# Reordered instruction lists of three engines in the projection and attention part of a cross-attention plus mixture-of-experts kernel

### What is the reference?

```python
# per batch element: x (100, 512), context (361, 512), 32 heads of 16
q = layernorm(x) @ Wq.T
k, v = split(context @ [Wk; Wv].T)          # interleaved
q, k = rmsnorm(q), rmsnorm(k)               # per head
x = x + softmax(q @ k.T / 4) @ v
h = layernorm(x)
p = softmax(h @ gate_w.T)                   # 16 experts, the best 6 are kept
x = x + sum_e p[e] * (silu(h @ w_gate[e].T) * (h @ w_up[e].T)) @ w_down[e].T
```

### What was edited?

The order of calls in three engines' lists is changed. No instruction is added or left out; one evacuation (the query's second half) goes from ScalarE to VectorE.

```diff
 ScalarE:
             key_weights_hi(1)
+            squares(1)
             value_weights_hi(0)
-            squares(1)
-            value_weights_hi(1)
             rsqrt_guess(1)
             squares(2)
+            value_weights_hi(1)
+            squares(3)
             evacuate(0, 0)
+            query_hi()
             evacuate(0, 1)
-            squares(3)
-            query_hi()
+            copy_v(0)
+            evacuate(1, 0)
             rsqrt_guess(2)
-            evacuate(1, 0)
-            evacuate(1, 1)
-            copy_v(0)
             exps(0)
+            split_hi(0)
             copy_v(1)
             exps(1)
+            exps(2)
+            copy_v(2)
             evacuate(2, 1)
-            split_hi(0)
-            exps(2)
             exps(3)
-            copy_v(2)
+            exps(4)
             evacuate(3, 1)
-            for s in range(4, STEPS):
+            for s in range(5, STEPS):
 VectorE:
             newton_steps(0)
+            key_weights_lo(1)
             normed(0)
             key_parts(0)
-            key_weights_lo(1)
+            sums(1)
             value_weights_lo(0)
-            sums(1)
-            sums(2)
             newton_steps(1)
             normed(1)
             value_weights_lo(1)
             query_lo()
+            sums(2)
             sums(3)
+            evacuate(1, 1)
             newton_steps(2)
             normed(2)
+            normed(3)
             key_parts(2)
-            normed(3)
             key_parts(3)
             evacuate(2, 0)
             evacuate(3, 0)
 TensorE:
             project_v(1, range(KT // 2))
-            project_v(2, range(1))
             project_v(0, range(KT // 2, KT))
             stack_transposes(1)
-            project_v(1, range(KT // 2, KT))
+            project_v(2, range(1))
             pe.wait_ge(consts, CONSTS_V)
             scores(0)
+            project_v(1, range(KT // 2, KT))
             project_v(2, range(1, 2))
-            stack_transposes(2)
             scores(1)
+            project_v(2, range(2, 3))
             values(0)
             scores(2)
-            stack_transposes(3)
+            project_v(2, range(3, KT))
             values(1)
             scores(3)
-            project_v(2, range(2, KT))
+            stack_transposes(2)
+            values(2)
+            stack_transposes(3)
             scores(4)
-            for s in range(2, STEPS):
+            scores(5)
+            for s in range(3, STEPS):
```

### What does the profiler show before the change?

One profiled execution on the slowest core, in us unless ns is written; L12 is line 12 of the kernel. 1 busy time (PEld: TensorE's weight loads), 2 busy tenths in 40 slices (PEclk: granted clock), 3 DMA queues, 4 the chain that ended last, 5 costly groups with the idle time before them and its releaser, 6 DMA issues.

```text
span 152.0 us, 2357 instructions; the slowest of 8 cores (150.1 to 152.0 us)
## 1 busy us (share of the span) xinstructions
PE 139.4 (92%) x917; PEld 96.6 (64%) x917; DVE 123.2 (81%) x160; ACT 99.0 (65%) x101; POOL 1.5 (1%) x16
## 2 busy tenths in 40 slices
PE   0989979977899799999999999999999999999992
PEld 0426367646567377777777777777777777777781
DVE  0454967897998889999999989898998989898341
ACT  3045068477999589994949679494959769480210
POOL 2000000000000100000000000000000000000000
PEclk9999999999999999999999999999999999999999
DMA  5999999999300999999999999999999999100001
GB/s 131 211 298 257 348 393 323 306 336 328 140 4 13 334 297 302 306 325 351 321 358 351 338 356 336 330 369 332 347 343 354 341 326 392 71 0 0 0 0 54
DMA packets 6277, 39.23 MB, mean 258 GB/s; under 512 B 692, under 2 KB 892, under 8 KB 2044
## 3 DMA queue, kind: packets, MB, share of 16 engines
q1 hardware_dynamic: 6268, 39.10, 77.0%
HBM read 38.90 MB, written 0.20 MB: 257 GB/s over the span
## 4 chain that ended last, share of the span: by engine, by line
PE 68%; DMA 10%; DVE 8%; ACT 5%; issue 4%; SPq 2%; ACTq 0%
PE g_bank L951 20%; PE u_bank L951 20%; PE y_bank L972 18%; DMA w_v<-in_w_qv 10%; PE at_bank L962 2%; PE acc_bank L860 2%; PE s_bank L841 1%; ACT probs L424 1%; ACT w_hi L382 1%; SPq L311 1%; PE lg_bank L1001 1%; DVE ms L550 1%; PE g_bank L1001 1%; DVE kn L575 1%; DVE wv_lo L636 1%
## 5 line engine op out<-in xcount | busy, mean ns | idle before, releaser
L540 DVE TENSOR_TENSOR w_lo<-raw,w_hi 128x2048 fp32r<-128x2048 f32 x33 | 74.5, 2283 | 0.1
L382 ACT ACTIVATE w_hi<-raw 128x2048 fp32r<-128x2048 f32 x31 | 57.3, 1913 | 0.0
L510 ACT ACTIVATE a_hi<-at_bank 128x400 fp32r<-128x400 f32 x11 | 5.6, 505 | 25.1 <-PE at_bank L962 25.1
L972 PE MATMUL y_bank<-w_hi,a_hi 128*100 128x512 f32 x40 | 15.8, 395 | 0.0
L972 PE MATMUL y_bank<-w_hi,a_lo 128*100 128x512 f32 x40 | 15.7, 393 | 0.0
L972 PE MATMUL y_bank<-w_lo,a_hi 128*100 128x512 f32 x40 | 15.7, 392 | 0.0
L951 PE MATMUL u_bank<-w_hi,h_hi 128*100 128x512 f32 x44 | 14.4, 408 | 0.0
L951 PE MATMUL g_bank<-w_hi,h_hi 128*100 128x512 f32 x44 | 13.9, 396 | 0.3 <-ACT h_hi L493 0.3
L951 PE MATMUL g_bank<-w_lo,h_hi 128*100 128x512 f32 x44 | 13.8, 394 | 0.0
L951 PE MATMUL g_bank<-w_hi,h_lo 128*100 128x512 f32 x44 | 13.7, 393 | 0.0
L951 PE MATMUL u_bank<-w_lo,h_hi 128*100 128x512 f32 x44 | 13.7, 392 | 0.0
(11 more groups left out here) (143 smaller groups left out, 188.3 us busy)
## 6 DMA issues: line engine op xcount, KB each, us to landing
raw<-in_w_moe SPq DMA_DIRECT2D x33, 1024.0 KB, 15.3
ck<-in_ck SPq DMA_DIRECT2D x4, 448.0 KB, 7.7
w_q<-in_w_qv SPq DMA_DIRECT2D x2, 512.0 KB, 11.8
w_v<-in_w_qv SPq DMA_DIRECT2D x2, 512.0 KB, 16.0
head_sb<-in_head SPq DMA_DIRECT2D x1, 352.0 KB, 3.3
out<-x SPq DMA_DIRECT2D x2, 100.0 KB
```

The lines of the kernel that those rows point to most:

```text
L382: nc.scalar.activation(part(u, 0)[:, :, :], raw[raw_index(u)][:, :, :], ACT.Copy).then_inc(hi_made, 1)
L510: nc.scalar.activation(a_parts[j % 2][0][:, :, :].rearrange("p k t -> p (k t)"), at_bank[:, j % 2, 0:FT * N], ACT.Copy).then_inc(a_hi_made, 1)
L540: nc.vector.tensor_tensor(part(u, 1)[:, :, :], raw[raw_index(u)][:, :, :], part(u, 0)[:, :, :].bitcast(F32), ALU.subtract).then_inc(lo_mad ...
L972: last = nc.tensor.matmul(y_bank[0:N, :], a_parts[j % 2][a][:, f, :], part(u, b)[:, f, :], start=(j == 0 and f == 0 and n == 0), stop=(j = ...
```

### How fast was the old version?

| | us |
|---|---|
| median of 3 runs (153.37 to 170.18) | 154.0 |
| the profiled execution's own time | 153.84 |
| its span | 152.0 |
| TensorE busy | 139.4 (92%) |
| VectorE busy | 123.2 (81%) |
| ScalarE busy | 99.0 (65%) |
| first matmul of an expert starts | 52.73 |
| V projection (L801): starts of two matmuls in a row | 32.63, 32.86 |
| longest waits of TensorE from 10 to 58 us: key weights' lo | 1.0 |
| the same, evacuation of keys by VectorE | 0.8 |

### What was expected?

VectorE was taken to bound the feed-forward start: TensorE's 5.5 us from 32.0, evacuation to about 38.1 and 9.0 us of splits put first outputs at 47.1 against 47.29, about 0.2 us gained: 153.8 us, range 153.0 to 154.7.

### What happened to the run time?

New time over old: 1.0231, so slower.

The changed kernel took 156.67 to 157.64 us in four executions where the kernel before took 153.37 and 154.0 us in two on the same chip: the ratio is 1.0231, with a 95% interval of 1.0164 to 1.0298. (Both medians, 163.8 and 161.58 us, contain disturbed runs, which the ratio leaves out.) The forecast was 153.8 us within 153.0 to 154.7, so the kernel is slower where no change was forecast; whether by more than 2% the interval leaves open.

The account below looks back on a forecast made before the run.

Parts of the forecast that it names:

- VectorE's splits of the expert weights cap what the first outputs can gain: Before the feed-forward part: VectorE idles only 0.39 us there, so first outputs gain at most that plus the last evacuation's gain.
- The query's sum 2 us sooner: Query norm: the sum of the query's squares starts at about 20.0 instead of 22.17, no longer behind the value weights.
- the last norm at about 32.0: Ahead of attention: with both norms in a row, the last is done at about 32.0 instead of 34.33.
- step 1's scores then: Start of attention: step 1's scores follow the last norm at about 32.0, not at 34.79.
- the first scores 3 us sooner: Start of attention: the first scores start about 3 us sooner.
- The exps end about 1.7 us sooner, which nobody uses: End of attention: the exps end about 1.7 us sooner, with no gain for the feed-forward part after it.
- TensorE's own length: Feed-forward part after attention: its time is set by TensorE's own work, so exps ending sooner gain nothing.
- ScalarE's early weight split as the way to slower: A 1.9 us split delays second V copy, values and transposes; evacuation slips over 1 us: 155.2 us; slower had chance 0.03.
- where 37.5 was forecast: Third key tile: 5.5 us of TensorE work from 32.0 starts VectorE's last evacuation at about 37.5, before at 37.30.
- The sum: Up to the first outputs: evacuation ends about 38.1, 9.0 us of splits give 47.1 against 47.29, about 0.2 us gained.

Follow-up runs that it names:

- the second measurement: The changed kernel run again later without an edit, against the kernel before on the same chip: ratio 1.0211 (1.015 to 1.0273).

### Why was the prediction wrong?

**Main cause.** The kernel became slower because TensorE now stands idle for about 1.5 us in two places, ahead of step 3's value products and ahead of the second layer norm's transposes, and behind such a gap it is mostly granted half its clock (1.2 instead of 2.4 GHz) for some microseconds. In the slowest core's trace the first 32 matmuls of the expert part, most of them at half clock, took 9.61 instead of 6.44 us. With both gaps filled by dummy matmuls the ratio to the kernel before fell from 1.0211 and 1.0231 (two measurements of the changed kernel) to 1.0050, and in the trace no core was at half clock from 36 to 60 us. With ScalarE's last evacuation put back ahead of the fifth exps, exps(4), and 13 instead of 8 dummy matmuls ahead of the second layer norm's transposes it fell to 1.0083. In the kernel before, the second gap alone, widened from 0.78 to 1.64 us by leaving out four dummy matmuls, gave 1.0178. Contention with the earlier weight transfers is ruled out as the main cause: they start as early in the kernel with both gaps filled (420 GB/s from 48 to 52 us on core 3, 385 in the changed kernel).

Point by point:

- *VectorE's splits of the expert weights cap what the first outputs can gain at about 0.4 us; 0.2 us were forecast.* The cap held on the core that was read: the outputs came at 46.90 instead of 47.29 us, 0.39 us sooner.
- *The query's sum 2 us sooner, the last norm at about 32.0, step 1's scores then, the first scores 3 us sooner.* Held: 19.99, 31.69 and 31.75 us; the first scores came 3.2 us sooner. The first expert matmul came 0.40 us sooner.
- *"The exps end about 1.7 us sooner, which nobody uses, as the feed-forward part after it is TensorE's own length."* This is the step that failed. The 1.7 us came exactly so, but they are not neutral: the eight dummy matmuls, which only keep TensorE busy, sit at a fixed place behind attention, so ending sooner doubled the idle time behind them, from 0.78 to 1.54 us. And TensorE's own length was taken at the clock of the trace before, as if the change could not touch it: its first 32 matmuls of the feed-forward part took 9.61 instead of 6.44 us. The clock was no term of the sum and no rival, and the first gap, 1.55 us ahead of step 3's value products, was not in the walk through the lists either. The trace before had what a rival needed: the gap of 0.78 us and the dummy matmuls ahead of it.
- *ScalarE's early weight split as the way to slower, through a late second V copy and an evacuation over 1 us later (155.2 us).* Not it: TensorE had no wait from step 1's scores at 31.75 us up to the last transposes, and VectorE's last evacuation started at 37.38 us, where 37.5 was forecast. ScalarE did hold up TensorE, but through another item of its list, the last evacuation behind the fifth exps, and the harm was done by the clock and not by the length of the wait.
- *The sum rested on core 3.* It was read as the kernel's usual behaviour because it was slowest. On that core the value weights landed late (ScalarE waited 4.4 us for them, and at most 3.1 us on the six typical cores), which pushed VectorE's chain back by 1.2 us. On six of the other seven cores the last VectorE evacuation came 21.2 us after the query's product started, and the changed list takes 22.3 us: there the change is 1.1 us worse up to the splits and 0.6 us up to the first expert matmul (36.1 us on four cores before, 36.7 us now), hidden in this reading by the late transfer. That fits a part of the 0.5 to 0.8% that stay when the clock is repaired, but no run isolates it. So that a gain was seen at all where one was forecast (0.2 us for the first outputs, 0.39 measured) is luck: it belongs to the one core whose value weights were latest.

The Trainium skill, in "TensorE: Matmul & The Clock Gate", section "What's actually happening", says that the array's default is the throttled clock and that activity releases it, at 1.2 and 2.4 GHz. The granted clocks of 0.5 and 1.0 here agree with the two levels.

### What carries over to other kernels?

When work ahead of a wait is made shorter, write down what TensorE does in the time that is won: a gap that grows can cost more than the change gains, and a fixed number of dummy matmuls ahead of a wait must be sized anew with each reordering. Here 0.5 to 0.95 us of idle time did no harm on any core in the runs shown, and 1.54 to 1.65 us cost up to 3 us, though not on every core. Length is no safe guide alone: a wait of 1.45 us with 13 dummy matmuls close behind it let no core's clock fall. And read the stretch on a second and third core before a sum is built on the slowest one, as its lateness may come from a transfer and not from the list.

### What did the runs show of the hardware?

- A gap of about 1.5 us was enough to bring the half clock, but not always. Ahead of the second layer norm's transposes, with only the first gap filled, three of eight cores fell behind 1.54 or 1.55 us and five did not; in the kernel before with four dummy matmuls fewer, seven of eight fell behind 1.64 or 1.65 us. In the attention steps six or seven of eight fell behind 1.55 us each time. In the changed kernel with the last evacuation put back ahead of the fifth exps and 13 dummy matmuls, TensorE waited 1.44 or 1.45 us for the first outputs, and none fell. How long they stayed differed as well: core 2 of the changed kernel from 41 to 44 us, core 0 in the second measurement from 41 to 51 us, both in the attention steps' matmuls, and core 3 of the changed kernel from about 53 to 59 us with TensorE busy throughout on 512-column matmuls from 56 us on.
- A third value of the granted clock, 0.81, appears in every trace of the experiments, in the projections, on all eight cores, from about 16 to 20 us on, and again in the expert part, from 62 to 67 us on. (With only the first gap filled, cores 6 and 7 did not have it the second time, while cores 4 and 5 of their die did.) In the changed kernel with the evacuation put back it held until 30 to 33 us; in the kernel before with four dummy matmuls fewer, cores 0 to 3 were back at 1.0 by 26 us and the others at 31 to 33 us, with TensorE at work all the while. In the traces of the first measurement, before and changed, no core showed it. Core 5 of the changed kernel with the evacuation put back:

```profile
20.00:28.00 8.00, 8.00 (x44) 6.52 (x43) 6.36 (x13) 6.56 (x9) 0.00 (x0) 0.81 1.01 342
28.00:36.00 8.00, 8.00 (x77) 5.38 (x77) 6.92 (x17) 5.80 (x8) 0.00 (x0) 0.88 0.99 339
```

The Trainium skill, in "TensorE: Matmul & The Clock Gate", section "Seeing it yourself", describes a peak-current limiter that takes a whole die to 13/16 of the clock when three or more of its cores run dense matmuls. The value of 0.81 agrees with 13/16. In the second measurement of the changed kernel, though, cores 0 and 1 had 0.81 from 20 to 28 us and cores 2 and 3 of the same die 0.88, so they did not leave it together.
